# A transformer block's attention stage: order of stores and fills, place of the weights' parts, and halves of the probabilities

### What does this kernel compute?

```python
def block(x, ctx, tau, delta):
    a = layernorm(x)
    q, k, v = a @ Wq.T + bq, ctx @ Wk.T + bk, ctx @ Wv.T + bv      # 16 heads of 32
    p = softmax((q @ k.T * tau + delta) / sqrt(32))                # 64 keys a head
    x = x + (p @ v) @ Wo.T + bo
    h = layernorm(x)
    shared = silu(h @ sh_up + sh_up_b) @ sh_down + sh_down_b
    w, e = top_k(softmax(h @ gate_w.T), 2); w = w / w.sum()
    y = sum(w[i] * (silu(h @ up[e[i]] + up_b[e[i]]) @ down[e[i]] + down_b[e[i]]) for i in (0, 1))
    return x + y + shared
```

### What was edited?

Of the first 13 fills, four instead of eight are issued ahead of the tiles, all of them ahead of the values' placing, and nine in tiles 1 to 9 (five in tiles 2 to 6 before); the second 13 start at tile 12 instead of 11. The values are placed in vblk batch by batch, in tiles 1 to 3 after the first, instead of two batches at a time. The stores of rows TB and TB + 1 are issued one by one between loads. On ScalarE, weight_parts stands ahead of q_out instead of behind the copy of the turned output in tiles 0 to 25, and in tile 0 x_hi(TB + 2) and a guess_1 stand behind that copy; GpSimd's part of the weights stands ahead of q_lo. In tiles 26 to 31 (and from turn_probs(26) on), the high and the low half of the probabilities are turned, copied and multiplied with a semaphore each: the two products with the high half for all eight pairs first, the one with the low half behind them.

```diff
--- before.py
+++ after.py
@@ -176,7 +176,7 @@
         delta_s = pro(B * SK)
         HALF = TB // 2
         FIRST = TB + 1
-        FIRST_FILLS, SECOND_FILLS = 8, 11
+        FIRST_FILLS, SECOND_FILLS = 4, 12
         LAST_Q = TILES - KB - 3
         stat0 = pro(FIRST * 6).rearrange("p (t c) -> p t c", t=FIRST)
         mv0 = pro(FIRST * 2).rearrange("p (t c) -> p t c", t=FIRST)
@@ -318,6 +318,7 @@
             sem("scores_done"), sem("max_done"), sem("sub_done"), sem("exp_done"), sem("plo_done"))
         pturn_done, pT_ready, att_done, head_steps = (
             sem("pturn_done"), sem("pT_ready"), sem("att_done"), sem("head_steps"))
+        pturn_lo, pT_lo_ready = sem("pturn_lo"), sem("pT_lo_ready")
         olo_done, oturn_done, oT_ready, proj_done = (
             sem("olo_done"), sem("oturn_done"), sem("oT_ready"), sem("proj_done"))
         xres_loaded = s2("xres_loaded")
@@ -497,27 +498,25 @@
                     r = slice(j * DK, (j + 1) * DK)
                     for h in range(2):
                         sp.dma_start(kblk[r, h, :, :, j * SK:(j + 1) * SK], k_parts[r, h]).then_inc(kblk_ready, 16)
-                def place_values(u):
-                    sp.wait_ge(v_split, u + 1)
-                    for b in range(2 * u, 2 * u + 2):
-                        src = slice(b % 2 * SK, (b % 2 + 1) * SK)
-                        for j in range(2):
-                            r, c = slice(j * SK, (j + 1) * SK), slice(j * DK, (j + 1) * DK)
-                            for h in range(2):
-                                sp.dma_start(vblk[r, h, b, :, c], v_parts[src, h, u, :, c]).then_inc(vblk_ready, 16)
-
-                for f in range(FIRST_FILLS // 2):
+                def place_values(b):
+                    sp.wait_ge(v_split, b // 2 + 1)
+                    src = slice(b % 2 * SK, (b % 2 + 1) * SK)
+                    for j in range(2):
+                        r, c = slice(j * SK, (j + 1) * SK), slice(j * DK, (j + 1) * DK)
+                        for h in range(2):
+                            sp.dma_start(vblk[r, h, b, :, c], v_parts[src, h, b // 2, :, c]).then_inc(vblk_ready, 16)
+
+                for f in range(FIRST_FILLS):
                     fill(f)
                 sp.wait_ge(ln1_done, TB + 1)
                 sp.dma_start(xin[:, 0, :], x[TB + 2]).then_inc(xin_loaded[0], 16)
                 place_values(0)
-                for f in range(FIRST_FILLS // 2, FIRST_FILLS):
-                    fill(f)
+                sp.wait_ge(xlo_done, TB + 1)
+                store_x(sp, TB)
                 sp.wait_ge(ln1_done, TB + 2)
                 sp.dma_start(xin[:, 1, :], x[TB + 3]).then_inc(xin_loaded[1], 16)
-                for m in range(TB, TB + 2):
-                    sp.wait_ge(xlo_done, m + 1)
-                    store_x(sp, m)
+                sp.wait_ge(xlo_done, TB + 2)
+                store_x(sp, TB + 1)
                 for m in range(TB, TB + 2):
                     turn_x(sp, m)
@@ -562,10 +561,10 @@
                             sp.dma_start(x1_rows[:, k, :], xrows[k, :, 0:D]).then_inc(x1_loaded[k], 16)
                             sp.dma_start(estage[:, k, :], late_source(k)).then_inc(estage_loaded[k], 16)
                         load_pair(sp, 2)
-                    if n == 1:
-                        place_values(1)
-                    if 2 <= n < 2 + FILLS - FIRST_FILLS:
-                        fill(FIRST_FILLS + n - 2)
+                    if 1 <= n < B:
+                        place_values(n)
+                    if 1 <= n < 1 + FILLS - FIRST_FILLS:
+                        fill(FIRST_FILLS + n - 1)
                     elif SECOND_FILLS <= n < SECOND_FILLS + FILLS:
                         fill(FILLS + n - SECOND_FILLS)
@@ -765,7 +764,12 @@
                         gate_out(n - 4)
                     act.wait_ge(pturn_done, n + 1)
                     act.wait_ge(att_done, n)
-                    act.activation(pT, probT_ps, ACT.Copy).then_inc(pT_ready, 1)
+                    if n <= LAST_Q:
+                        act.activation(pT, probT_ps, ACT.Copy).then_inc(pT_ready, 1)
+                    else:
+                        act.activation(pT[:, HI], probT_ps[:, HI], ACT.Copy).then_inc(pT_ready, 1)
+                        act.wait_ge(pturn_lo, n - LAST_Q)
+                        act.activation(pT[:, LO], probT_ps[:, LO], ACT.Copy).then_inc(pT_lo_ready, 1)
                     if n > LAST_Q + 1:
                         n_hi(n - 2)
                     if n == 0:
@@ -776,22 +780,23 @@
                         guess_1((TB + 2) % 2, 2)
                     if 1 <= n <= LAST_Q:
                         guess_2(n)
+                    if n <= LAST_Q:
+                        weight_parts(n)
                     if q < TILES:
                         q_out(q, 4 * (q // KB) - 4)
                     if 1 <= n <= LAST_Q:
                         n_hi(n - 1)
-                    if n == 0:
-                        x_hi(TB + 2)
-                    if m < TILES:
+                    if m < TILES and n >= 1:
                         guess_1(m % 2, m - TB)
                     if n > LAST_Q:
                         weight_parts(n)
                     act.wait_ge(oturn_done, n + 1)
                     act.activation(oT, turn16_ps, ACT.Copy).then_inc(oT_ready, 1)
-                    if n <= LAST_Q:
-                        weight_parts(n)
-                    else:
+                    if n > LAST_Q:
                         guess_2(n)
+                    if n == 0:
+                        x_hi(TB + 2)
+                        guess_1(m % 2, m - TB)
                     if m < TILES:
                         x_hi(m)
@@ -929,16 +934,16 @@
                         q_lo(KB + 1)
                     if n + 1 < TILES:
                         p_lo(n + 1)
+                    if n < TILES:
+                        pool.wait_ge(wst_hi, n + 1)
+                        pool.tensor_tensor(early_weights(n, LO), wstage[:, n % 2, :], early_weights(n, HI), ALU.subtract
+                                           ).then_inc(wst_split, 1)
                     if n + KB + 2 < TILES:
                         q_lo(n + KB + 2)
                     if n == 0:
                         x_lo(TB + 2)
                     if 1 <= n <= LAST_Q:
                         n_lo(n - 1)
-                    if n < TILES:
-                        pool.wait_ge(wst_hi, n + 1)
-                        pool.tensor_tensor(early_weights(n, LO), wstage[:, n % 2, :], early_weights(n, HI), ALU.subtract
-                                           ).then_inc(wst_split, 1)
                     if n > LAST_Q:
                         n_lo(n - 1)
                     if TB + n + 3 < TILES:
@@ -1569,7 +1574,13 @@
                 def turn_probs(m):
                     pe.wait_ge(plo_done, m + 1)
                     pe.wait_ge(pT_ready, m)
-                    transposes(pe, probT_ps, phl[:, m % 2], PAIRS).then_inc(pturn_done, 1)
+                    if m <= LAST_Q:
+                        transposes(pe, probT_ps, phl[:, m % 2], PAIRS).then_inc(pturn_done, 1)
+                    else:
+                        for h, done in ((HI, pturn_done), (LO, pturn_lo)):
+                            for r in range(PAIRS):
+                                last = pe.transpose(probT_ps[:, h, r, :], phl[:, m % 2, h, r * P:(r + 1) * P], ident)
+                            last.then_inc(done, 1)
                 def next_scores(m, banks):
                     pe.wait_ge(q_ready, 4 * (m // 4) + 4)
@@ -1586,18 +1597,30 @@
                     if n == 0:
                         project_q(KB + 1, first_q_ps[0])
                         pe.wait_ge(q_hi, KB + 1)
-                    if n % (2 * TB) == 0:
-                        pe.wait_ge(vblk_ready, 16 * 8 * (n // (2 * TB) + 1))
+                    if n == 0:
+                        pe.wait_ge(vblk_ready, 16 * 4)
+                    elif n == TB:
+                        pe.wait_ge(vblk_ready, 16 * 4 * B)
                     if 1 <= n <= LAST_Q:
                         project_o(n - 1)
                     pe.wait_ge(pT_ready, n + 1)
                     pe.wait_ge(olo_done, n)
                     if n >= 4:
                         pe.wait_ge(logits_ready, n - 3)
-                    for r in range(PAIRS):
-                        for k, (h, i) in enumerate(PRODUCTS):
-                            mm = pe.matmul(att_ps[:, r, 0:VW], pT[:, h, r, :], vblk[:, i, n // TB, r, :],
-                                           start=(k == 0), stop=(k == 2))
+                    if n <= LAST_Q:
+                        for r in range(PAIRS):
+                            for k, (h, i) in enumerate(PRODUCTS):
+                                mm = pe.matmul(att_ps[:, r, 0:VW], pT[:, h, r, :], vblk[:, i, n // TB, r, :],
+                                               start=(k == 0), stop=(k == 2))
+                    else:
+                        for r in range(PAIRS):
```

(7 more changed lines are left out.)

### What does the profiler show before the change?

One profiled execution on the slowest core, in us unless ns is written; L12 is line 12 of the kernel. 1 busy time (PEld: TensorE's weight loads), 2 busy tenths in 40 slices (PEclk: granted clock), 3 DMA queues, 4 the chain that ended last, 5 costly groups with the idle time before them and its releaser, 6 DMA issues.

```text
span 1020.5 us, 22864 instructions
## 1 busy us (share of the span) xinstructions
PE 940.0 (92%) x8250; PEld 619.0 (61%) x8250; DVE 585.0 (57%) x1071; ACT 520.7 (51%) x931; POOL 485.2 (48%) x413
## 2 busy tenths in 40 slices
PE   4979999999999768999979999999999999999994
PEld 3435555555556445666757776767666666767672
DVE  5879898989877765775545543333333333333332
ACT  4667888888888765634434532323232332323230
POOL 6467777777776553257845103323232323323232
PEclk9989999999999998999989999999999999999998
DMA  9688998899986446479998657667666666666653
GB/s 318 194 237 226 278 284 198 260 271 295 267 248 167 124 135 197 156 259 349 373 380 268 232 127 108 105 106 100 114 97 107 102 100 107 104 107 103 110 77 50
DMA packets 233008, 189.85 MB, mean 186 GB/s; under 512 B 169795, under 2 KB 170310, under 8 KB 232774
## 3 DMA queue, kind: packets, MB, share of 16 engines
q1 hardware_dynamic: 213424, 144.56, 51.2%
q0 software_dynamic: 17792, 42.74, 22.0%
q10 hardware_dynamic: 1686, 1.09, 0.4%
HBM read 61.30 MB, written 91.40 MB: 150 GB/s over the span
## 4 chain that ended last, share of the span: by engine, by line
PE 64%; DVE 12%; ACT 9%; DMA 8%; issue 3%; POOL 2%; SPq 1%; DVEq 0%; ACTq 0%; POOLq 0%
PE psum L457 56%; DMA arena<-in_ffn_w 4%; ACT arena L768 3%; PE psum L449 3%; PE psum L1441 2%; PE psum L1599 1%; DMA arena<-in_wqT 1%; DVE arena L1180 1%; ACT arena L790 1%; DMA out<-arena 1%; PE psum L1444 1%; DVE small L1183 1%; DVE arena L1371 1%; ACT arena L648 1%; DVE psum L1193 1%
## 5 line engine op out<-in xcount | busy, mean ns | idle before, releaser
L457 PE MATMUL psum<-arena 128*128 128x256 f16 (+3 forms) x5496 | 764.8, 300 | 20.0 <-ACT arena L740 11.0
L457 PEld LDWEIGHTS psum<-arena 128*128 128x128 f16 (+1 forms) x5496 | 473.2, 98 | 281.9 <-issue 15.9
L1013 POOL DMA_INDIRECT out<-arena x78 | 121.0, 1551 | 323.5 <-DVE arena L1427 323.2
L862 ACT ACTIVATE arena<-arena 128x512 f32 x78 | 56.2, 722 | 172.0 <-DVE arena L1427 172.0
L1409 DVE CAST arena<-arena 128x512 f16<-128x512 f32 x78 | 33.3, 427 | 163.2 <-ACT arena L847 163.2
L847 ACT ACTIVATE arena<-psum,small 128x256 f32<-128x256 f32 x156 | 65.4, 470 | 114.3 <-PE psum L457 114.3
L1427 DVE SCALAR_TENSOR_TENSOR arena<-psum,arena 128x512 f32<-128x512 f32 x78 | 58.6, 751 | 95.6 <-PE psum L457 93.8
L449 PE MATMUL psum<-small,arena 128*128 128x128 f16 x1104 | 78.2, 219 | 5.4 <-POOL arena L881 2.3
L886 POOL TENSOR_TENSOR arena<-arena 128x1024 f16<-128x1024 f32 x32 | 68.0, 2126 | 25.9 <-ACT arena L667 25.9
L992 POOL DMA_INDIRECT sorted_rows<-arena x64 | 66.0, 1031 | 18.6 <-issue 9.7
L449 PEld LDWEIGHTS psum<-small,arena 128*128 128x128 f16 x1104 | 63.9, 98 | 17.2 <-issue 9.1
(11 more groups left out here) (156 smaller groups left out, 985.5 us busy)
## 6 DMA issues: line engine op xcount, KB each, us to landing
sorted_rows<-arena SPq DMA_DIRECT2D x26, 804.0 KB, 5.3
arena<-in_ffn_w SPq DMA_DIRECT2D x72, 256.0 KB, 4.1
xrows<-arena SPq DMA_DIRECT2D x32, 512.0 KB, 3.0
arena<-in_x SPq DMA_DIRECT2D x56, 256.0 KB, 4.3
arena<-xrows SPq DMA_DIRECT2D x32, 256.0 KB, 6.2
out<-arena SPq DMA_DIRECT2D x32, 256.0 KB, 5.2
x_parts<-arena SPq DMA_DIRECT2D x24, 256.0 KB, 3.3
arena<-xrows POOLq DMA_DIRECT2D x18, 256.0 KB, 6.5
```

Of the source, the lines that this page charges most:

```text
L457: last = eng.matmul(dst, lhs(a, k), rhs(c, k), start=(n == 0), stop=(n == 3 * KB - 1))
L862: act.activation(wbias[:, u, :], downb[:, bass.ds(place, 1), :].rearrange("p o n -> p (o n)"), ACT.Copy, scale=slot_meta[:, n % NMETA, u, ...
L1013: pool.indirect_dma_start(out=out[:, :], out_offset=bass.IndirectOffsetOnAxis(ap=slot_meta[:, n % NMETA, u, 0:1].bitcast(U32), axis=0), in ...
```

### What were the times without the change?

| what | before |
|---|---|
| median of 3 runs | 1025.76 us (1022.64 to 1028.82) |
| profiled execution, its own time | 1022.18 us |
| its span | 1020.5 us |
| granted TensorE clock, mean | 0.984 |
| busy: TensorE, VectorE, ScalarE, GpSimd | 92%, 57%, 51%, 48% |
| attention tiles: first and last copy of the probabilities | 54.84 us and 380.5 us |
| stretch 84 to 292 us: TensorE, VectorE, ScalarE, GpSimd busy | 197.39, 186.37, 180.10, 158.43 us of 208 |

### What did the forecast say?

A stalled queue was taken to bound the first attention tiles, VectorE the middle, a copy everything waits for the last six. Gains of 3 + 1.4 + 2.4, about 7 us, gave 1019 us, from 1013 to 1025.

### What happened to the run time?

New time over old: 1.0052, so slower.

The changed kernel takes 1029.24 us (median of 7 runs, 1027.03 to 1034.1), the kernel before 1025.25 us in the runs beside it (1021.31 to 1028.82). The ratio is 1.0052, with a 95% interval from 1.0029 to 1.0074: slower by half a per cent, where 7 us less were forecast. The profiled execution took 1027.03 us, its span is 1025.3 us (1022.18 and 1020.5 before), the mean granted clock 0.980 (0.984).

A forecast was written before the change was run, and what follows sets the result against it.

The forecast's parts named there:

- the one on the middle tiles: Middle tiles: ScalarE's weight parts leave the loop, VectorE holds the shorter period; 0.075 us a tile over 19 tiles, 1.4 us.
- The alternation of 10.49 and 10.34 us: Middle tiles: copies of the probabilities start at these alternate distances; VectorE was to hold the shorter one.
- ScalarE's wait: Middle tiles: ScalarE's weight parts leave the loop and fill its wait for q, part of the 1.4 us gain.
- The start: First attention tiles: row stored first, turned output's copy put ahead; 3 us net, as the low clock may fall on project_q.
- The last six: Last six tiles: half-size copies let two thirds of the products lie under the second; 0.4 us a tile, 2.4 us.
- The prediction's strongest way to a slower kernel: Fills in tiles 1 to 9 delay stores and turned rows, halves' waits eat their gain; about 1029 us, slower at 0.04.

### Why was the prediction wrong?

**Where the loss came from.** The forecast was 1019 us, 7 us faster; measured were 1029.24 against 1025.25 us. The step that failed is the one on the middle tiles: that ScalarE's weight parts would leave the loop and fill its wait for q, while VectorE "holds the shorter period" of 10.34 us, a gain of 1.4 us. VectorE did bound the loop, but its instructions do not have fixed lengths. GpSimd's subtraction for the weights came earlier with ScalarE's part and lay across one of the two norms that VectorE computes in a tile (TENSOR_SCALAR of 128x512 f32, the second layer norm), which went from 0.55 to 0.97 us in every middle tile; the distance of tiles went from 10.42 to 10.75 us, 4.6 us over 14 tiles. With this part of the change alone on the kernel before, the kernel took 1030.33 against 1023.84 us. With all orders of the change kept and GpSimd's subtraction replaced by a short instruction (0.52 instead of 1.16 us), the distance was 10.32 us and the kernel took 1022.89 us against 1023.9. So the collision is the main cause, and it is shown.

**What was misread in the profile before.** The alternation of 10.49 and 10.34 us was read as ScalarE's loop and VectorE's loop taking turns. In the timeline of the kernel before VectorE bounds both tiles: ScalarE starts the first step of the root (L616) 0.04 us after VectorE's BATCH_NORM_AGGREGATE, in the tile of 10.34 us as in that of 10.49, and what alternates is VectorE's other norm, L1063:

```profile
216.59 0.18 DVE L1056 BATCH_NORM_AGGREGATE small<-small 128x2 f32<-128x6 f32 x1
216.81 0.29 ACT L616 ACTIVATE small<-small 128x1 f32<-128x1 f32 x1
...
218.12 0.85 DVE L1063 TENSOR_SCALAR arena<-arena,small 128x512 f32<-128x512 f32 x1
...
227.09 0.18 DVE L1056 BATCH_NORM_AGGREGATE small<-small 128x2 f32<-128x6 f32 x1
227.31 0.29 ACT L616 ACTIVATE small<-small 128x1 f32<-128x1 f32 x1
...
228.62 0.69 DVE L1063 TENSOR_SCALAR arena<-arena,small 128x512 f32<-128x512 f32 x1
```

Both lengths are the same kind of collision, with GpSimd's subtraction for the low half of the normed rows; alone the instruction takes 0.55 us. In the groups of the kernel before it had a mean of 772 ns where the other norm, the same form, had 546. A mean above the shortest of its form was the sign, and the prediction never took it.

**Why the place counts.** The collision that was there before cost little, the new one costs all of its length. With both norms at 546 ns the distance is 10.32 us, and VectorE then stands 0.13 us for the end of project_o ahead of its residual addition. A stretch of L1063 comes just ahead of that and takes up these 0.13 us first. Estimated from these rows, 0.15 and 0.30 us of stretch give 10.34 and 10.49 us, as the kernel before has them. The second layer norm has no such slack behind it: 10.32 and its 0.43 us are the 10.75 measured.

**ScalarE's wait.** That the weight parts would fill ScalarE's wait for q was right: the wait ahead of q's copy fell from 1.3 to 0.2 us. It brought nothing, as VectorE bounds the loop; ScalarE then waited 0.5 us for the stretched norm instead.

**The start.** Forecast were 3 us net out of 8, with TensorE idling again and the low clock falling on project_q. This came as said: project_q took 4.81 us instead of 2.75. The gain up to tile 3 was 1.6 us, about half of what was forecast: the copies of tiles 1 and 2 came 1.9 and 2.0 us earlier, and then tile 2 took 10.75 instead of 10.32 us, as the instruction of its second layer norm took 1.12 us.

**A wait that the prediction did not see.** The values of the last batch are placed in tile 3 instead of tile 1, and ScalarE's weights of tile 4, now earlier in their tile, wait until all values are placed: 2.09 us, with a slow project_o of 4.42 us behind it. Tiles 3 to 7 lost 3.6 us, of which the collision explains at most about 1.3 (an estimate, four tiles of 0.33). With the values placed a tile earlier the wait was gone, but the kernel that had this was not measurably faster than the one it was derived from, 1028.75 and 1029.69 us. With the weights' parts back in their places the wait was gone as well.

**The last six.** 0.4 us a tile was forecast and 0.42 measured at the high clock (9.78 to 9.36 us), so the mechanism and the size were right. The sum over six did not show: the stretch took 48.96 against 48.85 us, with one tile at 12.35 us at the low clock where the kernel before has one of 11.05, and with the halves alone on the kernel before the time was 1024.32 against 1023.84 us, no difference. A kernel without halves, with the weights' parts alone, had a tile of 12.96 us there too. Whether the low clock takes the gain or chance does is open.

**The other side.** The prediction's strongest way to a slower kernel gave 1029 us, the measured time, by fills that would delay stores and turned rows so that project_q waits. That the number is the measured one is luck, as the changed kernel has no such wait. The mechanism exists, though: with the weights' parts put back, the tiles came earlier and one project_q waited 2.29 us for the DMA of turned rows, and with the values placed earlier and GpSimd's order put back one waited 1.21 us. In the changed kernel the wait in tile 4 had already delayed those tiles, which may be why it has none; that was not tried. With the weights' parts put back the ratio was 1.0016 (0.9982 to 1.0051), so this is rather a gain not kept than a loss. What causes that wait is open: around it a fill was issued in every tile, as in the kernel before, while the row stores and loads of SyncE's queue came some 4 us later than there, behind the placing of the last values.

### What carries over to other kernels?

An instruction moved into another engine's idle time can lengthen a neighbour that it shares nothing with in the program. Before moving work on GpSimd, list VectorE's critical instructions of the same form and compare their means with the shortest: 772 against 546 ns is a collision already there, and the new place has to be checked in time against both of them. What a collision costs depends on the wait behind it: 0.15 us ahead of a wait of 0.13 us cost almost nothing, 0.43 us with no wait behind it cost 0.43. Putting the instruction back in GpSimd's order only, with ScalarE's order left changed, was no repair: it met the other norm, and the distances were 10.17 and 11.28 us in turns.

### What did the runs show of the hardware?

VectorE's TENSOR_SCALAR of 128x512 f32 from SBUF to SBUF takes 0.55 us alone, and when it started while GpSimd worked on a TENSOR_TENSOR it ended about 0.28 us after that one, unless its own 0.55 us ended later (0.97 us for L1212; 0.55 us where it started 0.12 us ahead of GpSimd's end, in the kernel with the short instruction). It was held by two of them in a row as well (1.52 us, in the kernel with GpSimd's order put back). The Trainium skill, "SBUF — State Buffer", section "Who interferes with whom", says that tensor_scalar is among the operations that can take the pair of ports that VectorE shares with GpSimd, and that the one that issues second "fully blocks". The trace agrees: the length follows GpSimd's end, not a share of bandwidth. The order of the two is less plain than first come, first served: the norm of 1.52 us is recorded from 220.88 us and GpSimd's second subtraction from 220.96 us, and yet GpSimd's was done at 222.11 us and the norm at 222.40. BATCH_NORM_STATS2 of 128x512 f32 took its 0.68 us under GpSimd's L901 without delay (at 188.71 us).

The waiting goes the other way too: GpSimd's L901 took 1.34 us where it started during L1212's stretched run, at 188.46 us, and 1.16 us where it did not, as in the kernel with GpSimd's order put back.
